# Six early pairs in place of ten on the second pair of spread banks, with new orders on every engine

**Profiler page.** How to read it: one execution, slowest core, us unless ns; L and a number is a source line. 1 busy time by engine, 2 the same in 40 slices (tenths; PEclk the granted TensorE clock), 3 DMA queues, 4 the chain that set the end, 5 groups by cost and what they waited for, 6 DMA issues and landing times.

```text
span 274.8 us, 4827 instructions
## 1 busy us (share of the span) xinstructions
PE 251.8 (92%) x1713; PEld 181.4 (66%) x1713; DVE 221.4 (81%) x347; ACT 160.0 (58%) x293; POOL 167.3 (61%) x150
## 2 busy tenths in 40 slices
PE   2596999998599999999998999999999999999993
PEld 2453365344358677687784687778777778888882
DVE  5699999999969999898999798879989946622322
ACT  3379394279548769864067568371463863368840
POOL 0335999867314889989977379619668950032510
PEclk9979599999779999999999999999999999999999
DMA  5995999601200000100000120000000001000011
GB/s 170 369 385 125 145 154 143 94 0 46 91 0 1 4 0 16 45 0 2 0 4 0 43 56 8 32 0 2 0 0 2 0 5 38 2 0 2 0 41 38
DMA packets 11527, 14.18 MB, mean 52 GB/s; under 512 B 2800, under 2 KB 9584, under 8 KB 11120
## 3 DMA queue, kind: packets, MB, share of 16 engines
q1 hardware_dynamic: 11504, 13.87, 21.3%
HBM read 11.05 MB, written 1.25 MB: 45 GB/s over the span
## 4 chain that ended last, share of the span: by engine, by line
PE 70%; DVE 19%; issue 6%; DMA 2%; SPq 1%; ACT 1%; DVEq 0%; ACTq 0%
PE ps L829 30%; PE ps L964 15%; DVE state L1049 5%; PE ps L871 5%; PE ps L844 4%; PE ps L861 4%; DVE ps L1042 3%; PE ps L933 3%; PE ps L918 3%; PE ps L945 3%; DVE w L436 2%; DMA z<-scale_flat 2%; SPq L485 1%; PE ps L878 1%; DVE magnitude L1101 1%
## 5 line engine op out<-in xcount | busy, mean ns | idle before, releaser
L750 POOL TENSOR_TENSOR state<-state,proj 128x512 f32<-128x512 f32 x64 | 81.9, 1297 | 12.7 <-DVE state L1049 12.6
L829 PE MATMUL ps<-late,w 128*128 128x256 f16 x768 | 89.5, 273 | 0.1
L829 PEld LDWEIGHTS ps<-late,w 128*128 128x128 f16 x768 | 74.3, 98 | 19.9 <-issue 7.4
L1049 DVE TENSOR_TENSOR_SCAN state<-decays,ps 128x512 f32<-128x512 f32 x64 | 75.3, 1207 | 0.7
L473 POOL TENSOR_TENSOR inter<-gelu,inter 128x512 f16<-128x512 f32 x32 | 36.9, 1159 | 44.7 <-ACT inter L734 44.7
L964 PE MATMUL ps<-w,inter 128*128 128x256 f16 x384 | 45.4, 273 | 0.0
L1042 DVE TENSOR_TENSOR ps<-ps,proj 128x1020 f32<-128x1020 f32 x32 | 39.1, 1222 | 6.7 <-PE ps L861 6.5
L964 PEld LDWEIGHTS ps<-w,inter 128*128 128x128 f16 x384 | 37.5, 98 | 7.1 <-issue 1.4
L844 PE MATMUL ps<-mix,wproj 128*128 128x256 f32 x128 | 32.2, 402 | 5.7 <-DMA wproj<-w_chan 5.0
L1185 DVE SCALAR_TENSOR_TENSOR gelu<-ps,gm,gelu 128x512 f32<-128x512 f32 x32 | 23.4, 738 | 14.9 <-PE ps L829 11.2
L844 PEld LDWEIGHTS ps<-mix,wproj 128*128 128x128 f32 x128 | 25.1, 203 | 13.1 <-DMA wproj<-w_chan 5.0
(11 more groups left out here) (115 smaller groups left out, 306.2 us busy)
## 6 DMA issues: line engine op xcount, KB each, us to landing
inter<-packed SPq DMA_DIRECT2D x2, 1024.0 KB, 8.5
w<-scale_parts SPq DMA_DIRECT2D x16, 128.0 KB, 7.7
vstack<-vparts SPq DMA_DIRECT2D x48, 32.0 KB, 1.9
wproj<-w_chan SPq DMA_DIRECT2D x4, 256.0 KB, 3.6
late<-packed SPq DMA_DIRECT2D x1, 1024.0 KB, 12.2
xtok<-x_tok SPq DMA_DIRECT2D x4, 256.0 KB, 7.1
split_down<-scale_parts SPq DMA_DIRECT2D x8, 128.0 KB, 13.5
xT<-x_chan SPq DMA_DIRECT2D x3, 256.0 KB, 7.9
```

What stands on the lines that cost most here:

```text
L750: pool.tensor_tensor(state[:, i % RING, :], state[:, i % RING, :], unit(R, b), ALU.mult)\
L829: mm = pe.matmul(bank[:, T * half:T * half + T], w16[:, w, k, a, n * P:n * P + P], x2T16[:, b % 2, x, k, :], start=(at == 0), stop=(at == 5))
L1049: dve.tensor_tensor_scan(state[:, i % RING, :], decays[:, :], ps[:, kv_bank(i), :], 0.0, ALU.mult, ALU.add)\
```

**Starting point.**

| | before |
|---|---|
| median of three runs | 274.07 us |
| the profiled execution: its time, its span | 276.58 us, 274.8 us |
| PE (TensorE matmul) busy | 251.8 us, 92% |
| DVE (VectorE) busy | 221.4 us, 81% |
| POOL (GpSimd) busy | 167.3 us, 61% |
| ACT (ScalarE) busy | 160.0 us, 58% |
| granted TensorE clock, mean | 0.968 |
| chain that ended last | PE 70%, DVE 19%, issue 6%, DMA 2% |

**Reference program.**

```python
# 16 heads of 16 dims; S is a 16x16 state per head, carried over the 256 tokens
kv = k_t[..., :, None] * v_t[..., None, :]
o  = einsum('bhi,bhij->bhj', r_t, S + u[None, :, :, None] * kv)
S  = w[None, :, :, None] * S + kv
y  = (o * sigmoid(xg @ Wg.T)) @ Wo.T          # then layer norm with ln_w, ln_b
x  = layernorm(x + rwkv(x))
x  = layernorm(x + einsum('bln,bmn->blm', x, softmax(q @ k.T)))   # q, k from ctx_1024
inter = gelu(x @ Wgate.T) * (x @ Wup.T)       # MLP_DIM 2048, weights dequantised in the kernel
x  = layernorm(x + inter @ Wdown.T)
```

**Patch.**

`EARLY_PAIRS` goes from 10 to 6: pairs 0 to 5 alternate between banks 0, 1 and 6, 7, and pairs 6 to 31 use banks 0, 1 alone. The feed-forward stage's first use of bank 6 waits for scan 10 in place of scan 18, that of bank 7 for scan 11 in place of scan 19 (counted from 0). All orders, the banks of the small jobs and the lengths of the twelve fills are new. The sum of the fills is 68 matmuls in place of 74. The core of the diff:

```diff
-EARLY_PAIRS = 10
+EARLY_PAIRS = 6
...
-FILLS = [3, 9, 1, 4, 24, 2, 6, 7, 7, 5, 5, 1]
+FILLS = [4, 2, 5, 6, 2, 5, 12, 3, 14, 5, 5, 5]
...
     "vector": {
-        "bits": [17, 18, 20, 23, 25, 34, 48, 50, 55, 59, 62, 67, 70, 84, 86],
-        "fin": [54, 58, 130, 132, 178, 179, 230, 231],
+        "bits": [17, 18, 19, 21, 26, 34, 36, 41, 51, 53, 56, 59, 68, 76, 87],
+        "fin": [57, 60, 129, 130, 178, 179, 231, 232],
...
-        "kv": [15, 21, 26, 29, 35, 37, 41, 43, 82, 91, 94, 102, 106, 110, 114, 120, 124, 127, 131, 144, 150, 160, 165,
+        "kv": [15, 22, 25, 29, 35, 37, 42, 47, 81, 94, 98, 102, 106, 110, 114, 119, 123, 127, 133, 143, 150, 160, 165,
...
-        "mul": [97, 101, 105, 109, 113, 115, 118, 123, 161, 164, 167, 169, 174, 175, 182, 187, 210, 214, 215, 219, 223,
+        "mul": [93, 97, 105, 109, 113, 117, 118, 122, 161, 164, 167, 170, 174, 175, 180, 188, 210, 214, 216, 219, 223,
...
-        "norm1": [72, 73, 145, 146, 190, 192, 240, 243],
-        "norm2": [78, 79, 152, 153, 198, 199, 245, 247],
+        "norm1": [73, 74, 145, 146, 190, 193, 242, 243],
+        "norm2": [80, 82, 152, 153, 198, 199, 245, 247],
...
-        "scan": [16, 19, 22, 24, 27, 30, 32, 33, 36, 38, 39, 40, 42, 44, 45, 46, 88, 90, 92, 93, 98, 99, 103, 104, 107,
+        "scan": [16, 20, 23, 24, 27, 30, 32, 33, 38, 39, 40, 43, 44, 45, 48, 49, 84, 92, 95, 96, 99, 100, 103, 104,
...
-        "weight": [49, 51, 53, 56, 71, 74, 75, 85, 87, 89, 95, 96],
-        "x2lo": [81, 83, 155, 156, 203, 204, 248, 249],
+        "weight": [46, 52, 55, 58, 72, 75, 77, 86, 88, 89, 90, 91],
+        "x2lo": [83, 85, 155, 156, 203, 204, 248, 249],
...
     "tensor": {
...
-        "fill": [10, 17, 33, 36, 39, 41, 44, 47, 49, 52, 58, 61],
+        "fill": [12, 17, 26, 33, 37, 41, 43, 46, 49, 52, 58, 60],
...
-        "gate": [66, 73, 77, 83, 88, 93, 98, 101, 139, 143, 146, 150, 153, 157, 161, 165, 190, 193, 196, 201, 206, 208,
+        "gate": [63, 65, 75, 83, 87, 94, 98, 102, 139, 143, 146, 150, 153, 157, 161, 166, 189, 193, 196, 201, 204, 207,
...
-        "proj": [0, 2, 6, 19, 24, 25, 62, 63, 67, 68, 71, 82, 122, 123, 126, 127],
+        "proj": [0, 2, 6, 18, 19, 28, 38, 62, 66, 67, 71, 81, 121, 125, 126, 127],
...
-        "up": [72, 75, 81, 86, 92, 94, 99, 103, 141, 144, 149, 151, 155, 159, 163, 168, 191, 195, 197, 202, 207, 211,
+        "up": [64, 70, 82, 86, 91, 97, 99, 103, 141, 145, 149, 151, 155, 159, 163, 168, 191, 195, 198, 202, 206, 211,
...
-        "x2T": [59, 60, 136, 137, 183, 185, 230, 232],
+        "x2T": [59, 61, 136, 137, 183, 185, 230, 232],
...
-        "y": [42, 45, 119, 120, 164, 167, 218, 220],
+        "y": [44, 47, 116, 119, 164, 165, 218, 219],
```

More of the change, by code:

```diff
@@ L70 @@
 BANK_OF = {
[L71 to L79, removed]
+    "attT": [LEFT, RIGHT, LEFT, LEFT],
+    "bonus": [RIGHT, LEFT, RIGHT, LEFT],
+    "energy": [RIGHT, LEFT, LEFT, RIGHT],
+    "proj": [SUMS, LEFT, SUMS, LEFT, RIGHT, RIGHT, RIGHT, LEFT, RIGHT, LEFT, RIGHT, LEFT, LEFT, RIGHT, LEFT, RIGHT],
+    "qk": [RIGHT, LEFT, RIGHT, LEFT],
+    "x1T": [LEFT, RIGHT, LEFT, RIGHT, LEFT, RIGHT, RIGHT, LEFT],
+    "x2T": [LEFT, RIGHT, LEFT, RIGHT, LEFT, RIGHT, LEFT, RIGHT],
+    "xm": [LEFT, RIGHT, LEFT, RIGHT, LEFT, RIGHT, LEFT, RIGHT],
+    "y": [LEFT, RIGHT, LEFT, RIGHT, LEFT, RIGHT, LEFT, RIGHT],
 }
-FILLS = [3, 9, 1, 4, 24, 2, 6, 7, 7, 5, 5, 1]
+FILLS = [4, 2, 5, 6, 2, 5, 12, 3, 14, 5, 5, 5]
 STATS_ON = [["vector", "vector", "vector", "vector"], ["vector", "vector", "vector", "vector"], ["vector", "vector", "vector", "vector"], ["act", "act", "act", "vector"]]
@@ L86 @@
         "add": [139, 154, 205, 208, 250, 251, 262, 265],
-        "bits": [17, 18, 20, 23, 25, 34, 48, 50, 55, 59, 62, 67, 70, 84, 86],
-        "fin": [54, 58, 130, 132, 178, 179, 230, 231],
-        "first_w": [12],
-        "flat": [7],
-        "gmax": [11],
-        "init": [0],
-        "kv": [15, 21, 26, 29, 35, 37, 41, 43, 82, 91, 94, 102, 106, 110, 114, 120, 124, 127, 131, 144, 150, 160, 165,
-            170, 176, 193, 200, 206, 211, 216, 220, 224],
-        "max": [28, 47, 63, 100],
@@ L96 @@
-        "mix": [2, 3, 4, 5, 6, 9, 10, 13],
-        "mul": [97, 101, 105, 109, 113, 115, 118, 123, 161, 164, 167, 169, 174, 175, 182, 187, 210, 214, 215, 219, 223,
[4 rows of a table removed]
[L102 to L105, removed]
-        "scan": [16, 19, 22, 24, 27, 30, 32, 33, 36, 38, 39, 40, 42, 44, 45, 46, 88, 90, 92, 93, 98, 99, 103, 104, 107,
-            108, 111, 112, 116, 117, 121, 122, 125, 126, 128, 129, 133, 138, 147, 148, 157, 158, 162, 163, 166, 168,
-            172, 173, 177, 180, 194, 195, 201, 202, 207, 209, 212, 213, 217, 218, 221, 222, 225, 226],
@@ L109 @@
-        "spread_w": [8],
[3 rows of a table removed]
+        "bits": [17, 18, 19, 21, 26, 34, 36, 41, 51, 53, 56, 59, 68, 76, 87],
+        "fin": [57, 60, 129, 130, 178, 179, 231, 232],
+        "first_w": [13],
+        "flat": [10],
+        "gmax": [12],
+        "init": [0],
+        "kv": [15, 22, 25, 29, 35, 37, 42, 47, 81, 94, 98, 102, 106, 110, 114, 119, 123, 127, 133, 143, 150, 160, 165,
+            171, 176, 192, 200, 206, 211, 215, 220, 224],
+        "max": [28, 50, 65, 101],
+        "mix": [2, 3, 4, 5, 6, 7, 8, 11],
@@ new lines @@
+        "mul": [93, 97, 105, 109, 113, 117, 118, 122, 161, 164, 167, 170, 174, 175, 180, 188, 210, 214, 216, 219, 223,
[4 rows of a table added]
+        "post": [66, 67, 140, 141, 185, 189, 238, 239],
+        "pre": [62, 64, 134, 138, 184, 187, 235, 237],
+        "recip": [31, 54, 70, 126],
+        "rows3": [159, 166, 228, 230, 260, 261],
+        "scan": [16, 20, 23, 24, 27, 30, 32, 33, 38, 39, 40, 43, 44, 45, 48, 49, 84, 92, 95, 96, 99, 100, 103, 104,
+            107, 108, 111, 112, 115, 116, 120, 121, 124, 125, 128, 131, 135, 137, 147, 148, 157, 158, 162, 163, 168,
+            169, 172, 173, 177, 182, 194, 195, 201, 202, 207, 209, 212, 213, 217, 218, 221, 222, 225, 226],
@@ L113 @@
+        "spread_w": [9],
[3 rows of a table added]
         "stat3": [263, 266],
-        "weight": [49, 51, 53, 56, 71, 74, 75, 85, 87, 89, 95, 96],
-        "x2lo": [81, 83, 155, 156, 203, 204, 248, 249],
+        "weight": [46, 52, 55, 58, 72, 75, 77, 86, 88, 89, 90, 91],
+        "x2lo": [83, 85, 155, 156, 203, 204, 248, 249],
         "xx": [1],
@@ L118 @@
     "act": {
[L119 to L122, removed]
+        "attT": [25, 34, 65, 118],
+        "bonus": [21, 62, 85, 130],
+        "c16": [14, 23, 33, 35, 45, 54],
+        "codes": [5, 6, 11],
         "decay": [0],
-        "exp": [16, 27, 37, 69],
-        "gelu": [60, 62, 68, 70, 74, 76, 79, 84, 106, 110, 113, 114, 118, 120, 124, 125, 139, 142, 144, 147, 148, 153,
-            154, 157, 171, 174, 176, 177, 180, 183, 184, 187],
@@ L127 @@
[L127 to L135, removed]
[5 rows of a table removed]
@@ L141 @@
[L141 to L144, removed]
+        "exp": [17, 30, 38, 71],
+        "gelu": [56, 58, 66, 70, 73, 77, 78, 84, 109, 112, 113, 116, 120, 121, 124, 128, 139, 142, 143, 146, 149, 153,
+            154, 159, 171, 172, 174, 177, 181, 182, 185, 186],
+        "ihi": [60, 63, 69, 74, 75, 81, 82, 86, 111, 114, 117, 119, 122, 123, 125, 131, 141, 144, 147, 150, 152, 155,
+            157, 160, 173, 175, 178, 180, 183, 184, 187, 189],
@@ new lines @@
+        "ku": [12, 29, 67, 108],
+        "mixs": [7, 10, 15, 26, 42, 47, 51, 55, 76, 79, 80, 83],
+        "norm3": [110, 115, 156, 158, 190, 193],
+        "parts": [9],
+        "proj": [1, 4, 8, 19, 20, 24, 31, 53, 57, 59, 64, 68, 90, 94, 97, 100],
+        "qk": [13, 16, 28, 41],
+        "soft": [18, 32, 50, 89],
[5 rows of a table added]
+        "vhi": [2, 22, 61, 91],
+        "vmid": [3, 27, 72, 95],
+        "x1T": [43, 44, 99, 101, 133, 134, 165, 166],
+        "x2hi": [49, 52, 104, 105, 137, 138, 169, 170],
@@ L145 @@
     },
     "pool": {
-        "atti": [13, 27, 36, 85],
-        "bonus": [22, 43, 81, 105],
-        "ilo": [47, 48, 53, 55, 59, 61, 63, 66, 86, 89, 92, 93, 97, 99, 100, 101, 111, 114, 115, 119, 122, 125, 126,
+        "atti": [13, 27, 38, 84],
+        "bonus": [24, 45, 78, 104],
+        "ilo": [44, 48, 52, 57, 58, 62, 63, 65, 88, 90, 93, 94, 98, 99, 102, 103, 112, 115, 116, 119, 122, 125, 126,
             127, 128, 129, 130, 131, 132, 133, 134, 135],
-        "kur": [12, 42, 51, 98],
-        "mix": [3, 8, 10, 32, 33, 34, 37, 40, 69, 70, 71, 75],
@@ L153 @@
[L153 to L160, removed]
+        "kur": [11, 29, 49, 85],
@@ new lines @@
+        "mix": [5, 8, 14, 32, 34, 35, 37, 39, 69, 70, 71, 72],
+        "prod": [3, 4, 7, 9, 10, 12, 15, 17, 18, 19, 20, 21, 22, 23, 25, 26, 40, 41, 42, 43, 46, 47, 51, 53, 54, 59,
+            60, 61, 64, 66, 67, 68, 73, 74, 75, 77, 79, 80, 81, 82, 86, 87, 89, 91, 92, 95, 96, 97, 101, 105, 106, 107,
+            108, 109, 110, 111, 113, 114, 117, 118, 120, 121, 123, 124],
+        "rest1": [0, 16, 50, 76],
+        "unscale": [36],
+        "vlo": [1, 28, 56, 83],
+        "xlb": [6, 30, 33, 100],
@@ L161 @@
```

(24 more changed lines are left out.)

**Estimate beforehand.** The prediction took chains of short steps with VectorE nearly full as the bound to about 84 us, and TensorE from 80 us on. No net gate shift and -0.6 us in batch 1 gave 274.07 - 0.6 = 273.4 us, range 269.5 to 277.5.

**Effect.** Run time went up by 1.1%.

The changed kernel took 276.94 us (median of three runs, 276.92 to 278.59) against 274.07 us (272.95 to 275.88): 1.0111 times before, 95% interval 1.0058 to 1.0164. It is slower by about 3 us.

What follows compares the result with a forecast made beforehand.

Steps and rivals of the forecast that it cites:

- the term of -0.6 us for batch 1: TensorE, 140 to 180 us: the earlier second y may recover half of its 1.22 us idle time, -0.6 us.
- no net shift of the first gate (0 +- 1.5 us): First gate product, batch 0: expected near 84 us with less work ahead of it, so no net shift, 0 +- 1.5 us.
- The key product and the scan put ahead of the gate: VectorE before the first gate: key product (1.22 us) and scan (1.21 us) go partly into holes; 1.98 us idle before 80 us.
- the prediction's 2.43 us for the two: Slower case: two steps before the gate (2.43 us) not hidden, pairs 6 and 7 stalling scans; about 277.5 us; over 1% slower 0.23.
- The fear that pairs 6 and 7 would stall on one pair of banks: Batch 0 scans: stalled without the second bank pair, with the gate's two steps unhidden, about 277.5 us; over 1% slower 0.23.
- The hoped-for gain at 70 to 80 us: TensorE, busy 6.94 us at clock 0.66: less idle time and a held clock return some 3 us; over 1% faster 0.29.

**Why the prediction was wrong.**

It forecast a slight gain (273.4 us, 269.5 to 277.5); the changed kernel, called after below, took 276.94 us against 274.07 us before.

**Main cause, shown: VectorE is held up by GpSimd in the first norm of batch 1.** In after the two last steps of that norm (z<-z,rstd,xtok) took 1.36 and 1.30 us in place of 0.48 us each, because the new orders run GpSimd's instructions right beside them. TensorE's first x1 transpose of batch 1 waits for that norm, and TensorE's idle time between 140 and 150 us rises from 0.41 to 1.80 us. With GpSimd alone held back until both steps were done, the changed kernel took 276.44 us against 278.39 us on the same chip: 1.95 us of its 4.06 us above before in those runs, and some 1.9 of the 2.87 us between the medians forecast against. Four earlier runs with GpSimd held back (277.28 us) showed no gain in the time. But in both traces of the kernel with the hold alone the stretch from the last lo half of batch 0 (below) to the end of that norm is 1.9 to 2.0 us shorter than in after, as short as in before. The changed late orders behind the old early ones brought the same longer steps (1.35 and 1.30 us) and 1.84 us more in that stretch.

The Trainium skill, "GPSIMD Engine Reference", section 1 (Specifications), says that GpSimd shares its SBUF interfaces with VectorE and lists contention for VectorE instructions with two SBUF inputs. The trace agrees: these steps have two, and took 0.48 us alone and 1.30 to 1.36 us beside GpSimd.

**The step that failed: the term of -0.6 us for batch 1.** The prediction took TensorE for the limit from 80 us on, and expected that an earlier second y (the output product of the recurrent attention) in batch 1 would recover half of TensorE's 1.22 us of idle time between 140 and 180 us. VectorE's steps just ahead of the two y products did come earlier, by 2.9 and 4.3 us against the profile of before (130.05 and 130.39 us in place of 132.92 and 134.71), but that idle time rose to 2.60 us. TensorE was busy for 41.72 of the 42 us up to 142 us, but then it waited for VectorE: 0.93 us ahead of a projection, whose bank ScalarE empties only behind a square root that waits for VectorE's statistics, and 0.46 us ahead of the x1 transpose. The prediction took VectorE's steps at their lengths in the old order. The term of -0.6 us should have been +1.9 us: from the last lo half of batch 0 (the second lo half of x2, the last input of the first gate product) to the end, after takes 64.55 + 129.6 us and before 62.93 + 129.4 us.

**The second term, no net shift of the first gate (0 +- 1.5 us), was judged against a long execution.** The prediction set the first gate of after (near 84 us) against 85.30 us in before. After reached it at 81.38 us. But before's 85.30 us held 6.8 us of TensorE at half clock from 73 us on: a second profile of before reached the last lo half 0.9 us earlier, and one with a longer fill 3.4 us earlier. From that lo half to the end, before takes 192.3 us and after 194.2 us in every trace. Subtracted from the median spans on one chip (272.6 and 276.6 us), this puts the lo half at 80.3 us in before and 82.4 us in after; by the same working, the medians forecast against (274.07 and 276.94 us, less the 1.8 us by which the device time exceeds the span) put it at 80.0 and 80.9 us. So after reaches it some 1 to 2 us later, and not at the same time.

**What stays open** is what makes it later. By the traces the loss goes with the early orders. From the end of the eighth scan to the end of the first norm of batch 0, the four traces with before's early order took 36.4 to 36.6 us and the seven with after's 37.5 to 37.9 us; VectorE's wait for the second y of batch 0 in this stretch was 0.23 to 0.24 us in the four and 0.87 to 1.47 us in the seven. From there to the last lo half, at full clock, after's early order took 7.9 us in each of three traces, and before with one fill longer 7.1 us. Together that is some 2 us. Which wait sets it is not shown: no run took one of these away alone, and with the wait for y at 0.87 us in place of 1.47 us the first stretch was hardly shorter (37.5 to 37.6 us against 37.7 to 37.9 us). The timed runs do not settle it: before's early orders with after's late ones reached the lo half anywhere from 79.7 to 82.4 us by the subtraction above.

**What held.** The key product and the scan put ahead of the gate do fall into waits, as expected: moved out of the way, behind the halves, they made the kernel with GpSimd held back 2.6 us slower. Only the scan was new there, so the prediction's 2.43 us for the two counted too much: in before the key product already ran between the two lo halves, at 80.95 us. The fear that pairs 6 and 7 would stall on one pair of banks did not come true: given back the second pair, the changed kernel took 277.98 us, as long as without it (276.94 and 278.39 us). The hoped-for gain at 70 to 80 us, where the granted clock was 0.66 in the profile of before, was there in the profile of after (1.00), but by luck of that execution: in a second profile of after the clock was 0.83, as in a second one of before. The earlier release of the banks for the feed-forward stage let three gate and up products run in a row at 81.38 us, on an engine that in before was already busy for 9.69 of the 10 us from 80 us on.

**What to carry to other kernels.**

Read a fixed order by marks: if all that follows a step moves rigidly with it, compare the traces mark to mark, and one run's scatter ahead of the mark no longer hides what the change did behind it. Before VectorE's list is re-planned, look for steps of the same line with two lengths. Here the trace of before already had them: 1.30 and 1.29 us in the first norm of batch 0, 0.48 us in that of batch 1. The short ones began while GpSimd idled, and an order that fills that idle time takes it from VectorE. An engine with nothing urgent to do may be worth holding back: here a wait of 3.17 us on GpSimd made the kernel 1.95 us faster.

**What the runs showed of the hardware.**

VectorE's steps with all tensors in SBUF were held up beside GpSimd, by more than their own length. The 128x256 step with two such tensors, z<-z,rstd,xtok, stands 88 times in the eleven traces. The 65 that began while GpSimd idled took 0.48 to 0.49 us, eight of them with a GpSimd instruction beginning before their end. The 23 that began while a GpSimd instruction ran took 1.18 to 1.37 us, and ended 0.28 to 0.29 us after that instruction. x<-z,mv,rstd of 128x256, with one tensor, took 0.41 us when it began while GpSimd idled and up to 1.44 us when it did not. GpSimd's instruction that began during the first of the two steps in after was longer too, 1.45 us in place of 1.27 us; the one that was already running was not (1.16 us beside the step, and 1.16 us with GpSimd held back). Steps that read PSUM were not touched in the same stretches: the scans stayed at 1.21 us and the key products at 1.20 to 1.23 us.

In before TensorE waited 2.52 us up to 72.2 us, and from about 73 us the granted clock was at the lower of its two levels (1.2 of 2.4 GHz). That lasted 6.8 us in the profile read (0.66 over the 10 us from 70 us) and 3.4 us in the second profile of the same kernel (0.83). Both reached the end of the first norm of batch 0 at 73.3 us, and from the last lo half of batch 0 on everything came 0.90 us later in the first.
